# Graph layer on one core: h transposed as float32 and split on the way out of PSUM, the low parts of the forms shared by two engines, the first tiles and first chunk ordered by hand

## What was changed

h is kept as float32 from the relu to the transpose. TensorE transposes it as float32 (4 instead of 8 transposes a tile); ScalarE copies the transpose out of PSUM as float16 (the high part), and VectorE subtracts that from PSUM to make the low part. The cast on VectorE and the subtraction on GpSimd ahead of the transposes are gone. Of the low parts of the seven forms VectorE makes four and GpSimd three. Normalising is by tiles (groups of 1, 1, 2, 4, 4, ...) with fewer VectorE instructions. The weight is loaded from ScalarE's queue; its high part is made half by GpSimd and half by ScalarE. The first chunk of the main stage is prepared in single instructions over five steps (26 to 30); the second chunk is prepared after the loop over steps, as are the rest, where before it was at step 33. The order of the work within a step is changed on ScalarE and GpSimd.

```diff
-    STATS, RELU, HIGH, LOW, TRANS, EVAC, SUMS, TOP, REST = 9, 4, 3, 3, 1, -1, -2, -3, -4
-    STEPS = range(-STATS, NQ - REST)
-    GROUPS = [(0, 1), (1, 2)] + [(b, b + 2) for b in range(2, NB, 2)]
-    LOAD_AT = {8: 0, 27: 1}
-    FILL_AT = {29: 0, 33: 1}
+    DB = 4
+    STATS, RELU, TRANS, EVAC, TOP, REST = 7, 2, 1, -1, -2, -3
+    STEPS = range(-RELU, NQ - REST)
+    GROUPS = [(0, 1), (1, 2), (2, 4)] + [(j, j + 4) for j in range(4, NQ, 4)]
+    NORM_AT = {-1: 2, 2: 3, **{j0 - 3: g for g, (j0, j1) in enumerate(GROUPS) if j0 >= 8}}
+    STATS_AT = {-1: (2, 3, 4), 0: (5, 6), 1: (7,), 2: (8,), 3: (9, 10), 4: (11,), **{j - STATS: (j,) for j in range(12, NQ)}}
+    LOAD_AT = {8: 0, 26: 1}
+    FILL_AT = 26
...
-        p_t = [ps(f"p_t{i}", [P, 2, FC, 2, P], fp16) for i in range(2)]
+        p_t = [ps(f"p_t{i}", [P, 2, FC, P], fp32) for i in range(2)]
...
 # GpSimd
-            def low_part(j):
-                pool.wait_ge(high_done, j + 1)
-                pool.tensor_tensor(hp[:, j, :, F:2 * F], hf[:, j % HB], hp[:, j, :, 0:F], ALU.subtract)\
-                    .then_inc(h_ready, 1)
+            def low_rest(j):
+                pool.wait_ge(form_high, j + 1)
+                pool.tensor_tensor(forms[:, j, DB:7, H:2 * H], gt[:, j % GB, DB + 1:8], forms[:, j, DB:7, 0:H],
+                                   ALU.subtract).then_inc(form_rest, 1)
...
-                if 0 <= s + LOW < NQ:
-                    low_part(s + LOW)
-                if 0 <= s + SUMS < NQ:
-                    right_sums(s + SUMS)
+                if 0 <= s + REST < NQ:
+                    low_rest(s + REST)
+                if 0 <= s + EVAC < NQ:
+                    right_sums(s + EVAC)
...
 # ScalarE
-                after(act, h_ready, j + 1 - HB)
+                after(act, hT_done, j + 1 - HB)
...
-            def copy_hT(j):
+            def high_hT(j):
                 act.wait_ge(hT_done, j + 1)
                 after(act, gz_done, j - 1)
-                nc.scalar.activation(hT[:, j % 2], p_t[j % 2][:, :, :, :, :], ACT.Copy).then_inc(hT_ready, 1)
+                nc.scalar.activation(hT[:, j % 2, 0], p_t[j % 2][:, :, :, :], ACT.Copy).then_inc(hT_high, 1)
...
+            act.dma_start(wsb[:, :, 0, 0:H], w_v[0, :, :, H:FO]).then_inc(w_in, 16)
+            act.dma_start(wsb[:, :, 0, H:FO], w_v[0, :, :, 0:H]).then_inc(w_in, 16)
+            act.dma_start(wsb[:, :, 1, :], w_v[1]).then_inc(w_in, 16)
+            for g in range(2):
+                sqrt_var(g)
             for s in STEPS:
-                if s in NORM_AT:
+                if 0 <= s + TRANS < NQ:
+                    high_hT(s + TRANS)
+                if s in NORM_AT and s >= 0:
                     sqrt_var(NORM_AT[s])
-                if 0 <= s + TRANS < NQ:
-                    copy_hT(s + TRANS)
-                if 0 <= s + RELU < NQ:
-                    relu(s + RELU)
...
                 if 0 <= s + TOP < NQ:
                     high_forms(s + TOP)
                 if 0 <= s + EVAC < NQ:
                     take_g(s + EVAC)
+                if 0 <= s + RELU < NQ:
+                    relu(s + RELU)
+                if s + TRANS == 0:
+                    high_weight()
+                if s in NORM_AT and s < 0:
+                    sqrt_var(NORM_AT[s])
...
 # VectorE
-            def high_part(j):
-                dve.wait_ge(relu_done, j + 1)
-                nc.vector.tensor_copy(hp[:, j, :, 0:F], hf[:, j % HB]).then_inc(high_done, 1)
+            def low_hT(j):
+                dve.wait_ge(hT_high, j + 1)
+                nc.vector.tensor_tensor(hT[:, j % 2, 1], p_t[j % 2][:, :, :, :], hT[:, j % 2, 0], ALU.subtract)\
+                  .then_inc(hT_ready, 1)
...
-                nc.vector.tensor_tensor(forms[:, j, :, H:2 * H], gt[:, j % GB, 1:8], forms[:, j, :, 0:H], ALU.subtract)\
-                  .then_inc(form_ready, 1)
+                nc.vector.tensor_tensor(forms[:, j, 0:DB, H:2 * H], gt[:, j % GB, 1:DB + 1], forms[:, j, 0:DB, 0:H],
+                                        ALU.subtract).then_inc(form_ready, 1)
...
+            norm_stats(0)
+            norm_stats(1)
+            norm_scale(0)
+            largest_weight()
+            norm_scale(1)
+            scale_factors()
             for s in STEPS:
                 if 0 <= s + EVAC < NQ:
                     make_z(s + EVAC)
-                if 0 <= s + HIGH < NQ:
-                    high_part(s + HIGH)
-                    if s + HIGH == 0:
-                        split_weight()
-                if s in NORM_AT:
-                    norm_scale(NORM_AT[s])
+                if 0 <= s + TRANS < NQ:
+                    low_hT(s + TRANS)
+                if s + TRANS == 0:
+                    split_weight()
                 if 0 <= s + REST < NQ:
                     low_forms(s + REST)
-                if 0 <= s + STATS < NQ:
-                    norm_stats(s + STATS)
-                if s in FILL_AT:
-                    dve.wait_ge(w_ready if FILL_AT[s] == 0 else gz_done, 1 if FILL_AT[s] == 0 else NQ)
-                    chunk(0, FILL_AT[s], 0)
+                if s in NORM_AT and s >= 0:
+                    norm_scale(NORM_AT[s])
+                for j in STATS_AT.get(s, ()):
+                    norm_stats(j)
+                if s in NORM_AT and s < 0:
+                    norm_scale(NORM_AT[s])
+                if FILL_AT <= s < FILL_AT + 2:
+                    blocks(0, 0, 0, s - FILL_AT)
+                if FILL_AT + 2 <= s < FILL_AT + 5:
+                    left_sum(0, 0, s - FILL_AT - 2)
...
-            dve.wait_ge(form_ready, NQ)
-            pair(0, 0, 2)
+            dve.wait_ge(gz_done, NQ)
+            pair(0, 0, 1)
 # TensorE
-                pe.wait_ge(h_ready, j + 1)
+                pe.wait_ge(relu_done, j + 1)
                 after(pe, hT_ready, j - 1)
                 for u in range(2):
                     for c in range(FC):
-                        for part in range(2):
-                            last = nc.tensor.transpose(
-                                p_t[j % 2][:, u, c, part, :],
-                                hp[:, j, u, part * F + c * P:part * F + (c + 1) * P], ident[:, :])
+                        last = nc.tensor.transpose(p_t[j % 2][:, u, c, :], hf[:, j % HB, u, c * P:(c + 1) * P], ident)
                 last.then_inc(hT_done, 1)
```

More of the change, by code:

```diff
@@ L96, in graph_layer_kernel @@
         hf = h_ring[:, 0:2 * HB * F].rearrange("p (n u f) -> p n u f", n=HB, u=2)
-        hT = h_ring[:, 6 * F:10 * F].bitcast(fp16).rearrange("p (n e c a k) -> p n e c a k", n=2, e=2, c=FC, a=2)
+        hT = h_ring[:, 6 * F:10 * F].bitcast(fp16).rearrange("p (n a u c k) -> p n a u c k", n=2, a=2, u=2, c=FC)
         wparts = h_ring[:, 10 * F:14 * F].bitcast(fp16).rearrange("p (a c f) -> p a c f", a=2, c=FC)
         gt = work[:, 0:8 * GB * H].rearrange("p (n s f) -> p n s f", n=GB, s=8)
[L100 to L103, removed]
+        small = work[:, 8 * GB * H:8 * GB * H + 8 * NQ].rearrange("p (n j u) -> p n j u", n=4, j=NQ)
+        std, r1, rs, nb = [small[:, n] for n in range(4)]
+        ident = work[:, 8 * GB * H + 8 * NQ:8 * GB * H + 8 * NQ + P]
         pc = work[:, 0:7 * 257].rearrange("p (s f) -> p s f", s=7)
@@ L130, in graph_layer_kernel @@
         vstep = sem("vstep")
[L131 removed]
+        stats_done = sem("stats_done")
         std_ready = sem("std_ready")
@@ L216, in send @@
                     sp.dma_start(row_v[p, g], res[K * g:K * g + K].rearrange("p m f -> p (m f)")).then_inc(sent, 16)
[L218 to L223, removed]
+            for b in range(XR):
                 load_x(b)
@@ L232, in _ @@
             sp.wait_ge(form_ready, NQ)
+            sp.wait_ge(form_rest, NQ)
             load_z(0)
@@ L301, in _ @@
             pool.wait_ge(form_ready, NQ)
+            pool.wait_ge(form_rest, NQ)
             step(pool.memset(pc[:, M4, 256:257], 0.0))
@@ L346, in take_g @@
                 after(act, form_ready, j + 1 - GB)
+                after(act, form_rest, j + 1 - GB)
                 nc.scalar.activation(gt[:, j % GB, 0:6].rearrange("p (u s) f -> p u (s f)", u=2)[:, :, 0:FO], p_gz[j % 2][:, :, 0:FO], ACT.Copy,
@@ L401, in norm_stats @@
                 for u in range(2):
-                    last = nc.vector.bn_stats(stats[:, b % 2, 2 * e + u], xb[b % XR][:, u, e])
+                    last = nc.vector.bn_stats(stats[:, j % 2, u], xb[b % XR][:, u, e])
                 step(last)
[L404 to L411, removed]
+                for u in range(2):
+                    last = nc.vector.bn_aggr(mv[:, j, u], stats[:, j % 2, u])
@@ L413, in norm_scale @@
+                last.then_inc(stats_done, 1)
             def norm_scale(g):
-                b = slice(*GROUPS[g])
+                j = slice(*GROUPS[g])
+                mean, var = mv[:, j, :, 0], mv[:, j, :, 1]
                 dve.wait_ge(std_ready, g + 1)
-                step(nc.vector.reciprocal(r0[:, b], std[:, b]))
-                step(nc.vector.tensor_tensor(r1[:, b], r0[:, b], r0[:, b], ALU.mult))
```

(69 more changed lines are left out.)

56 lines of the change are left out of this document (27 added, 29 removed).

## The computation

```python
# x: (8192, 256) float32, adj: (8192, 8192) int32 of 0 and 1, weight: (512, 256), bias: (256,)
def reference(x, adj, weight, bias):
    h = jnp.maximum(_layernorm(x, axis=-1), 0.0)
    a = adj.astype(x.dtype)
    deg = jnp.sum(a, axis=1, keepdims=True)
    x1 = a @ h / deg
    return x + jnp.concatenate([x1, h], axis=1) @ weight + bias
```

## Baseline

| | before |
|---|---|
| median of 3 runs | 947.11 us (946.74 to 947.62) |
| profiled execution, its own time | 947.52 us |
| its span | 945.8 us |
| TensorE matmul busy | 893.1 us (94%) |
| VectorE busy | 836.8 us (88%) |
| GpSimd busy | 500.3 us (53%) |
| ScalarE busy | 185.3 us (20%) |

### Profiler output for the unedited kernel

The page is one execution under the profiler, slowest core; times in us unless marked ns, Lnnn a source line. Parts: engine busy times, 40 slices in busy tenths (PEclk is TensorE's granted clock), DMA queues, the critical chain, the costliest instruction groups (busy, mean ns, idle before and its releaser), DMA issues.

```text
span 945.8 us, 20508 instructions
## 1 busy us (share of the span) xinstructions
PE 893.1 (94%) x7810; PEld 753.6 (80%) x7810; DVE 836.8 (88%) x1071; ACT 185.3 (20%) x331; POOL 500.3 (53%) x612
## 2 busy tenths in 40 slices
PE   1978788999999999999999999999999999999996
PEld 1434346888888888888888888888888888888885
DVE  7899979998898899898888898889888888989994
ACT  3878772000000000000000000000000000000000
POOL 2688996445544544445555545555554555554430
PEclk9999999999999999999999999999999999999999
DMA  6375358999999999999999999999999999999921
GB/s 206 90 176 162 87 113 185 211 220 204 196 191 181 194 200 192 192 197 190 185 200 191 193 192 192 189 180 199 196 197 195 196 195 185 199 193 194 189 56 33
DMA packets 93140, 168.71 MB, mean 178 GB/s; under 512 B 10304, under 2 KB 11200, under 8 KB 93120
## 3 DMA queue, kind: packets, MB, share of 16 engines
q0 software_dynamic: 69632, 134.23, 78.2%
q1 hardware_dynamic: 23488, 34.23, 12.5%
HBM read 285.87 MB, written 16.78 MB: 320 GB/s over the span
## 4 chain that ended last, share of the span: by engine, by line
PE 94%; issue 3%; DVE 2%; DMA 0%; SPq 0%; ACT 0%; DVEq 0%; ACTq 0%
PE acc_a L582 47%; PE acc_b L582 24%; PE acc_c L582 12%; PE acc_b L572 5%; PE acc_a L572 5%; PE p_t L559 1%; DVE stats L402 0%; DMA ring<-in_L_gnn_weight_dram 0%; SPq L199 0%; DVE forms L437 0%; DVE ring L463 0%; DVE wmax L442 0%; DVE mv L406 0%; DVE work L182 0%; ACT ring L341 0%
## 5 line engine op out<-in xcount | busy, mean ns | idle before, releaser
L582 PE MATMUL acc_a<-forms,ring 128*128 128x256 f16 x4096 | 490.2, 273 | 2.8 <-ACT work L347 2.8
L582 PEld LDWEIGHTS acc_a<-forms,ring 128*128 128x128 f16 x4096 | 400.3, 98 | 52.3 <-ACT work L347 3.3
L274 POOL DMA_DIRECT2D stage<-in_adj_dram x256 | 148.4, 582 | 242.1 <-DVE ring L479 218.5
L582 PE MATMUL acc_b<-forms,ring 128*128 128x257 f16 (+1 forms) x2048 | 266.5, 273 | 0.0
L582 PEld LDWEIGHTS acc_b<-forms,ring 128*128 128x128 f16 x2048 | 200.1, 98 | 24.4
L479 DVE STREAM_TRANSPOSE ring<-stage 128x1024 uint32<-128x1024 uint32 x128 | 156.1, 1220 | 41.0 <-PE acc_c L582 40.9
L373 ACT ACTIVATE work<-acc_a 128x512 f32<-128x512 f32 x64 | 38.3, 598 | 674.9 <-PE acc_a L582 674.9
L484 DVE TENSOR_TENSOR ring<-ring 128x2048 f16<-128x2048 f16 x128 | 159.7, 1248 | 4.4
L476 DVE STREAM_TRANSPOSE ring<-stage 128x1024 uint32<-128x1024 uint32 x128 | 158.4, 1238 | 0.1
L582 PE MATMUL acc_c<-forms,ring 128*128 128x257 f16 x1024 | 133.9, 273 | 0.0
L487 DVE TENSOR_TENSOR ring<-ring 128x1024 f16<-128x1024 f16 x128 | 113.3, 885 | 4.4
(11 more groups left out here) (62 smaller groups left out, 493.1 us busy)
## 6 DMA issues: line engine op xcount, KB each, us to landing
stage<-in_adj_dram POOLq DMA_DIRECT2D x256, 512.0 KB, 8.9
stage<-in_x_dram SPq DMA_DIRECT2D x64, 128.0 KB, 3.0
out_dram<-stage SPq DMA_DIRECT2D x64, 128.0 KB, 2.1
work<-out_dram SPq DMA_DIRECT2D x128, 64.0 KB, 2.3
out_dram<-work SPq DMA_DIRECT2D x128, 64.0 KB, 1.7
ring<-in_L_gnn_weight_dram SPq DMA_DIRECT2D x2, 128.0 KB, 2.4
ring<-in_L_gnn_weight_dram SPq DMA_DIRECT2D x1, 256.0 KB, 3.9
biasb<-in_L_gnn_bias_dram SPq DMA_DIRECT2D x1, 128.0 KB, 3.5
```

What stands on the lines that cost most here:

```text
L274: pool.dma_start(stage[K * q:K * q + K, slot], adj_v[p, y, q]).then_inc(staged[slot], 16)
L582: last = nc.tensor.matmul(acc[to], ring_e[:, b, left, w, :, e], forms[:, 2 * (8 * y + w0 + w) + e, right, 0:width], start=(fresh and c == ...
```

## A guess before measuring

ScalarE's round was to bound the opening stage after VectorE: 18.4 + 31 x 3.85 + 2.75 + 1.5 = 142.0 us to the first product against 150.86, about 938 us, plus 2 for bubbles: 940 us, range 931 to 951.

## Timing with the edit

Change in run time: -0.86%.

| | before | after |
|---|---|---|
| median | 947.37 us (946.74 to 947.77, 4 runs) | 939.12 us (938.85 to 939.65, 4 runs) |
| ratio, 95% interval | | 0.9914 (0.9897 to 0.9931) |
| span of the profiled execution | 945.8 us | 937.7 us |
| first weighing starts | 22.44 us | 16.81 us |
| weighing of the fourth tile starts | 32.56 us | 30.77 us |

What follows compares the result with a forecast made beforehand.

Steps and rivals of the forecast that it cites:

- Everything up to the first product reaches the end: Opening stage: TensorE's gain or loss before the first product reaches the end undiminished, since the chunk products run without a break.
- The new limit, a round on ScalarE: Each opening-stage tile: ScalarE's copy, forms, eviction and relu plus TensorE's transposes set 3.7 to 4.2 us, likeliest 3.85.
- strongest way to slower: ScalarE's round: float32 transposes take 1.2 us or more, 4.3 us a tile, ending near 952 us; slower overall 0.18.
- Its own terms: ScalarE's round: copy 0.5, forms 0.85, eviction 0.5, relu 1.08, then float32 transposes of 1.2 us or more.
- VectorE sets the pace before: Opening stage before: VectorE sets the tile's pace; with its changed work and fewer normalising steps it falls to about 3.7 us.
- its new load: VectorE per tile: loses 0.55 us cast and about 0.5 us subtraction, gains 0.75 us PSUM subtraction; about 3.7 us.
- Sharing the low parts frees 0.5 us of VectorE: Forms' subtraction on VectorE: 384 of 896 columns go away, about 0.5 of 1.26 us a tile.
- Start 4 us earlier: Kernel start: transposes freed of cast and low part, weights on another queue, first two tiles normalised singly; about 4 us earlier.
- 2 us lost to bubbles: After the hurried start: 2 us added to the summed time for bubbles.
- Tail of 1.5 us from the last weighing to the first product: End of opening stage: the last tile needs some 1.5 us from its weighing to the first product.
- Spreading the first chunk's preparation: Tail of the opening stage: the first chunk is spread over steps where VectorE has no statistics left; no separate size given.
- the terms of the sum: Time to first product: start 18.4, 31 tiles at 3.85, 2.75, then tail 1.5: 142.0 us, plus 2 for bubbles.

Runs made afterwards that it cites:

- three reorderings and all low parts on VectorE: Kernel after with relu ahead of forms, last three tiles' evictions ahead of forms, weight loads behind first block, and all seven forms' low parts on VectorE: 943.60 us.
- three reorderings together: Kernel after with relu ahead of the forms, last three tiles' evictions ahead of the forms, and weight loads behind the first block on SyncE's queue: 929.85 us.

## Afterwards

### Why the prediction was right

The time came out at 939.12 us where 940 was forecast. The cause of the gain is a shorter opening stage: float32 transposes take h's cast off VectorE and its low part off GpSimd, which then holds VectorE's short instructions less. The tile falls from 3.97 to 3.73 us, 6.00 of the 8.16 us by which the first product comes earlier, and the main stage is untouched (794.9 and 795.0 us). With the float32 transposes alone the kernel before took 941.4 us, three quarters of the whole change's gain. Point by point:

- **Everything up to the first product reaches the end: right.** The first product came 8.16 us earlier and the span ended 8.1 us earlier.
- **The new limit, a round on ScalarE that holds TensorE's transposes between the relu and the copy: right, and shown.** The forecast was 3.7 to 4.2 us a tile, likeliest 3.85. The undisturbed round took 3.65 us, with 0.75 us of ScalarE waiting, the low end of the forecast's 0.75 to 1.25; over 25 tiles it was 3.73 us, since every fourth tile took 3.83 us (a square root stands in its round) and one 4.67 us (GpSimd issues loads of adj there). Transposes issued twice made the tile 0.40 us longer and the kernel 12.2 us slower. That run, 951.3 us, is also what the strongest way to slower had described (near 952 us with 1.2 us of transposes in the round), but not by its sum: ScalarE waited 1.18 us a tile for the transposes and the tile was 4.13 us, where the forecast put 4.3. Its own terms (0.5 + 0.85 + 0.5 + 1.08 + 1.2) give 4.13; most of the rest lies in the tail, 4.6 us where 1.5 were forecast. In the change itself the transposes took 0.66 us. The forecast named the order that makes this round, the relu last; it didn't weigh that the order costs part of the gain. With the float32 transposes alone, and the relu ahead of the forms as before, the tile was 3.61 us, shorter than the whole change's; in the kernel after, with the relu ahead of the forms, it was 3.52 us and the time 936.4 us.
- **VectorE sets the pace before: right (busy 97% of the stretch from 40 to 120 us), but half the story, and its new load mis-sized.** The forecast counted instructions: 0.55 us of cast and 0.5 us of subtraction away, 0.75 us added, down to about 3.7 us a tile. VectorE's busy time went from 77.43/80 of 3.97 us = 3.84 to 69.08/80 of 3.73 us = 3.22 us a tile. What was missed is that GpSimd held VectorE's instructions. With the float32 transposes alone, which by the forecast's counting leave VectorE where it was, the tile fell from 3.97 to 3.61 us and the kernel took 941.4 us, 6.4 us less than the 947.8 beside it; VectorE's 8-element product fell from 947 to 167 ns, and its normalising instructions together from 0.74 to 0.36 us a tile, about as much as the tile fell. With idle work of the old size put back on GpSimd that kernel took 955.4 us; that work also delays GpSimd's sums, so this number alone doesn't size the hold. The Trainium skill's page "SBUF — State Buffer", section "SBUF: two separate sides", says that VectorE and GpSimd share a pair of ports as an exclusive lock, held for a whole instruction, where VectorE's has two inputs in SBUF and GpSimd's reads SBUF; the trace agrees, with an 8-element product of 0.17 us that in the kernel before started 0.09 us behind GpSimd's subtraction, took 1.07 us and ended 0.01 us after it.
- **Sharing the low parts frees 0.5 us of VectorE: about right in size, wrong as a gain by itself.** VectorE's subtraction fell from 1.26 to 0.71 us; in the kernel after, with all of them on VectorE, it took 1.08 us instead of 0.68, and the time was 942.6 us, 3.5 us more (2.4 us between the two profiled executions). In the kernel before, with the sharing alone, it was 988.2 us: from 40 to 110 us ScalarE's evictions waited 23.9 us for GpSimd's share, though GpSimd was busy only 77% of the time (40 to 120 us). The parts of the change are not additive.
- **Start 4 us earlier, 2 us lost to bubbles: the sum right, the terms not.** The first weighing came 5.6 us earlier, the fourth only 1.8 us, so the bubbles cost 3.8: the hurried first tiles wait for statistics that come later (the third tile's relu, ahead of the second weighing, waited for VectorE until 21.4 us). The start itself lost time to the change: the weight loads on the second queue delayed the first block of x from 4.63 to 7.39 us. With them put behind that block the first and the fourth weighing both came 2.7 us earlier and the kernel took 936.7 us, 2.4 us less.
- **Tail of 1.5 us from the last weighing to the first product: the step that failed.** It took 4.66 us (138.04 to 142.70). ScalarE makes the forms of the last tile but one ahead of the last eviction and waits for GpSimd's sums: 1.92 us there, where from 40 to 120 us it waited for them 0.9 us in all. With the last three evictions ahead the idle time was 1.48 us, what the forecast had put, and the kernel took 934.8 us. Spreading the first chunk's preparation was worth what the forecast hoped: in one piece the kernel took 941.5 us, 2.4 us more.

In the terms of the sum: 16.81 + 118.48 (31 tiles, 3.82 us with the start's bubbles) + 2.75 + 4.66 = 142.70 us, against the forecast's 18.4 + 119.4 + 2.75 + 1.5 and 2 for bubbles, 144.0. A start 1.6 us and a pace 2.9 us (bubbles included) better than forecast paid for a tail 3.2 us worse. That the total came within 1 us of the forecast is in part luck.

### What to carry to other kernels

Where an engine takes in its own result by way of another engine (relu, transpose, copy), put its independent work between the two; here, moving the relu ahead of the forms and the eviction made the tile 0.21 us shorter. At the end of a pipelined stage the order that was harmless in the middle may hold the one instruction that the next stage waits for: write the last steps by hand; here that gave more (4.3 us) than any other single reordering. Before giving work to a second engine, count what it does already, what it holds while it does it and what waits for it: the same sharing was worth some 3 us in one kernel and cost 40 us in the other.

### What the runs showed of the hardware

- VectorE's and GpSimd's elementwise instructions with their inputs in SBUF held one another, in both directions: in the kernel before an 8-element VectorE instruction took 1.07 instead of 0.17 us beside GpSimd's 128x512 subtraction, and GpSimd's 128x128 sum took 1.15 instead of 0.46 us on average in the kernel with three reorderings and all low parts on VectorE. VectorE's 512-column subtraction with one operand in PSUM took 0.68 to 0.69 us in every run that has it.
- Four float32 transposes of 128x128 took 0.66 us, and from the first one's start (90.34) to the weighing behind them (90.83) 0.49 us; eight float16 ones took 0.61 us, and 0.44 us (29.08 to 29.52). So half as many float32 transposes cost TensorE about the same time.
- A longer idle stretch of TensorE ahead of the main stage was paid twice. After 4.66 us of idling (the kernel after) the first 16 products took 3.42 us at a granted clock of 0.53, after 2.81 us (the kernel before) 3.55 us at 0.52; after 1.48 us (last evictions first) they took 1.92 us and after 2.08 us (three reorderings together) 1.93 us, both at 1.00. The length alone doesn't order them: after 4.21 us (relu ahead of the forms) it was 3.00 us at 0.61. The 12 matmuls of a weighing took 2.75 us at the full clock (2.4 GHz), and 5.28 us at a granted clock of 0.50, the lower level (1.2 GHz), in the kernel with the float32 transposes alone after 4.61 us of idling.
